# A two-layer decoder on 8 cores: the second attention's query matrix is loaded after the state-space output

## What was changed

One wait is added in SyncE's program. w_q is now issued only once TensorE has finished y; its target, its size and its place in the order of the queue stay. All other code is the same.

```diff
             get(sp, "w_k")
             get(sp, "w_v")
             sp.wait_ge(mm["xtok"], NK)
             sp.wait_ge(mm["G"], 2)
+            sp.wait_ge(mm["y"], 1)
             get(sp, "w_q")
             sp.wait_ge(mm["WVO"], 4)
             get(sp, "w_o2")
```

## The program it belongs to

```python
x = _layernorm(x + L0_attn(x))                  # state-space mixer: projection, conv, scan, out projection
x = _layernorm(x + L0_xattn(x, ctx, seg))       # latent attention with rotary keys, 16 heads
x = _layernorm(x + L0_ffn(x))                   # gate/up/down weights looked up in a 16-entry table
x = _layernorm(x + L1_attn(x))                  # S4D convolution
x = _layernorm(x + L1_xattn(x, ctx, mask))      # second attention
x = _layernorm(x + L1_ffn(x))                   # fp8-rounded product
```

```python
q = (hidden_states @ Wq + bq).reshape(b, s, 16, 128).transpose(0, 2, 1, 3)   # Wq: 256 x 2048 f32, 2 MB
k = (encoder_hidden_states @ Wk + bk)...        # 4 key/value heads
v = (encoder_hidden_states @ Wv + bv)...
q, k = _rmsnorm(q, qn_w), _rmsnorm(k, kn_w)
probs = softmax(q @ k.T * scale + attention_mask)
out = (probs @ v) @ Wo
```

## The kernel as it stood

| | |
|---|---|
| median of 3 runs | 214.98 us (214.79 to 217.06) |
| the profiled execution | 214.45 us |
| its span on the slowest core (core 4) | 212.6 us |
| spans of the eight cores | 206.7 to 212.6 us |
| busy: TensorE, VectorE, ScalarE, GpSimd | 74%, 62%, 42%, 33% |
| chain that ended last: TensorE, VectorE, ScalarE, issue, DMA | 64%, 16%, 10%, 5%, 3% |
| DMA: mean rate over the span | 91 GB/s |
| DMA queues of kind "instruction" | 0.18 MB in 11 packets, 0.05 MB in 6 packets |
| core 4, 80 to 85 us: TensorE busy, granted clock, DMA share, rate | 5.00 us, 1.00, 1.05, 291 GB/s |
| core 4, 85 to 90 us | 1.50 us, 0.82, 1.01, 273 GB/s |
| core 4, 90 to 95 us | 5.00 us, 0.50, 0.99, 285 GB/s |
| core 4, 95 to 100 us | 4.31 us, 1.00, 1.04, 165 GB/s |

### Profiler output for the unedited kernel

One profiled execution on the slowest core, in us unless ns is written; L12 is line 12 of the kernel. 1 busy time (PEld: TensorE's weight loads), 2 busy tenths in 40 slices (PEclk: granted clock), 3 DMA queues, 4 the chain that ended last, 5 costly groups with the idle time before them and its releaser, 6 DMA issues.

```text
span 212.6 us, 3689 instructions; the slowest of 8 cores (206.7 to 212.6 us)
## 1 busy us (share of the span) xinstructions
PE 158.2 (74%) x1440; PEld 113.7 (53%) x1440; DVE 131.5 (62%) x274; ACT 90.0 (42%) x179; POOL 70.0 (33%) x142
## 2 busy tenths in 40 slices
PE   0011939899089999397899976889999799999610
PEld 0001324454036579383488634487586499988500
DVE  0699999995998728475447890523635723770164
ACT  2350670599988657023212143044334722154000
POOL 2459890398498700688400030000000400000000
PEclk9999985999959999759699999969999999789975
DMA  5999979300691009999400063000000000000000
GB/s 152 269 303 341 344 201 147 72 3 0 90 159 21 0 11 288 277 270 166 83 0 3 0 247 151 0 0 3 3 0 0 0 3 2 3 2 0 0 0 25
DMA packets 4961, 19.33 MB, mean 91 GB/s; under 512 B 688, under 2 KB 1264, under 8 KB 4336
## 3 DMA queue, kind: packets, MB, share of 16 engines
q1 hardware_dynamic: 3216, 14.71, 21.9%
q0 software_dynamic: 1728, 4.39, 13.4%
HBM read 23.36 MB, written 0.13 MB: 110 GB/s over the span
## 4 chain that ended last, share of the span: by engine, by line
PE 64%; DVE 16%; ACT 10%; issue 5%; DMA 3%; SPq 0%; ACTq 0%; DVEq 0%
PE ps L425 13%; PE ps L492 11%; PE ps L457 8%; ACT arena L892 5%; DVE arena L1222 5%; PE ps L834 3%; PE ps L603 3%; DMA params<-in_early 3%; PE ps L626 2%; DVE arena L1219 2%; PE ps L566 2%; PE ps L673 2%; PE ps L548 2%; PE ps L815 2%; PE ps L698 2%
## 5 line engine op out<-in xcount | busy, mean ns | idle before, releaser
L895 ACT ACTIVATE arena<-ps 128x512 f32<-128x512 f32 (+4 forms) x33 | 14.9, 526 | 26.0 <-PE ps L434 15.0
L492 PE MATMUL ps<-arena,dmat 128*32 128x384 bf16 (+2 forms) x324 | 19.4, 379 | 6.2 <-ACT w_lut L895 5.9
L892 ACT ACTIVATE arena<-arena 128x512 f32<-128x512 f32 (+3 forms) x27 | 16.7, 632 | 13.9 <-DVE arena L1219 10.4
L457 PE MATMUL ps<-arena,cdiag 128*128 128x512 f32 x32 | 16.4, 657 | 0.5 <-ACT wql L895 0.5
L492 PEld LDWEIGHTS ps<-arena,dmat 128*32 128x32 bf16 x324 | 8.2, 102 | 14.9 <-ACT w_lut L895 6.3
L892 ACT ACTIVATE arena<-rep,consts 128x1840 bf16<-128x1840 bf16 x8 | 14.2, 1818 | 0.0
L1652 POOL TENSOR_TENSOR arena<-arena 128x512 f32<-128x512 f32 x2 | 2.9, 1464 | 34.1 <-ACT arena L892 34.1
L465 PE MATMUL ps<-wst,ones 128*128 128x1 f32 x4 | 0.9, 304 | 15.7 <-ACT arena L892 15.7
L1222 DVE TENSOR_SCALAR arena<-rep,consts 128x1536 bf16<-128x1536 bf16 (+2 forms) x19 | 11.5, 643 | 0.1
L425 PE MATMUL ps<-arena 128*128 128x512 bf16 (+3 forms) x48 | 9.6, 356 | 2.4 <-issue 1.8
L1686 POOL DMA_DIRECT2D rep<-in_idx x12 | 7.0, 590 | 12.7 <-DVE U L1222 12.7
(11 more groups left out here) (272 smaller groups left out, 419.2 us busy)
## 6 DMA issues: line engine op xcount, KB each, us to landing
w_o<-in_w_o SPq DMA_DIRECT2D x2, 2048.0 KB, 14.0
arena<-in_w_q SPq DMA_DIRECT2D x1, 2048.0 KB, 16.0
rep<-in_idx POOLq DMA_DIRECT2D x4, 384.0 KB, 14.0
rep<-in_idx POOLq DMA_DIRECT2D x4, 345.0 KB, 9.3
rep<-in_idx POOLq DMA_DIRECT2D x4, 343.0 KB, 9.7
arena<-in_w_in SPq DMA_DIRECT2D x1, 1288.0 KB, 10.7
U<-in_w_uqT SPq DMA_DIRECT2D x1, 768.0 KB, 13.1
arena<-in_w_qr SPq DMA_DIRECT2D x1, 768.0 KB, 6.7
```

The costliest lines, as they stand in the source:

```text
L457: last = mmul(ps[:, k, :].rearrange("p (b t) -> p b t", b=2), cdiag[:, DIAGS.index(c), q, :], xpre[:, c, :, q:q + S], start=(q == 0), stop ...
L492: last = mmul(ps[32 * g:32 * g + 32, bank[("w", c)], 0:w], dmat[:, 1 if signs else 0, m, p, :], plane[:, g, :], start=(m == 0 and p == 0), ...
L892: return nc.scalar.activation(out_, in_, func, **kw_)
L895: return nc.scalar.activation(out_, in_, ACT.Copy)
```

## Expected

The prediction put TensorE's stop within y on the slowest core's path: 3.0 us from the stop plus 0.8 us from the last matmuls, 214.98 - 3.8 = 211.2 us, 80% between 208.8 and 214.8 us.

## Measured

Run time went down by 0.56%.

The changed kernel takes 213.53 us (median of 20 runs) against 214.79 us for the kernel before in the same comparison. The ratio is 0.9944, 95% interval 0.9916 to 0.9971: faster by 0.6%, about 1.2 us, where 3.8 us were forecast. One of the 20 executions, of 227.74 us, ran with a whole die slowed down and is not in the ratio.

What follows compares the result with a forecast made beforehand.

Steps and rivals of the forecast that it cites:

- The stop as late instructions: State-space output y: TensorE's idle after 162 matmuls, 3.50 us on core 4, looks like instructions arriving late behind full DMA engines.
- What sets the end of the stop: Within y on core 4: loads through near 86 us rather than 89 us, stop shrinking from 3.50 to about 0.5 us.
- The clock behind the stop: Last 26 matmuls of y on core 4, run at granted clock 0.5: about 0.8 us instead of 1.60 us.
- What is on the path: From y over VectorE and ScalarE to the transposed y: length hardly touched by TensorE's clock, so the 3.8 us counts.
- No harm from the later w_q: w_q load, moved behind y: lands near 103 us, before its reader near 169 us, so adds no wait.
- The rival: After y: w_q beside the third index load (1.5 MB) delays instructions or table planes up to 5 us, giving 216.5 us.

## Looking back

### Why the prediction was wrong

The direction was right and so was late instructions as the nature of the stop. What ends the stop, and with it the size, was not: 211.2 us was predicted, a gain of 3.8 us, and the change gave about 1.2 us.

- **The stop as late instructions.** TensorE stands for 1.7 to 3.5 us after 162 matmuls of the state-space output y; the prediction took this for instructions that arrive late behind data. It holds. One 16 KB packet of an instruction queue starts just before the stop or within it, takes 0.9 to 1.6 us, and TensorE goes on 1.3 to 1.5 us after its end. With w_k, w_v and w_q all moved behind y the packet starts 1.8 us after y's start on core 4 instead of 5.4 us, and no core stops.
- **What sets the end of the stop: the step that failed.** The prediction took the stop to end when the data in flight are through: with w_q gone the loads left beside y (w_qr2, w_f, w_k and w_v) would be through near 86 us, where the stop had ended near 89 us, and 3.0 us were taken off it. The stop shrank by 1.3 us on core 4, from 3.50 to 2.23 us, and in the mean by 0.5 us, from 2.53 to 2.01 us. The loads were through about when forecast: on core 4 the last of their packets started 4.7 us after y did, which is the forecast 86 us. But the stop does not end there, as TensorE goes on 2.5 us after the instruction packet starts, and that packet had never waited for w_q to get through.
- **The main cause** of the small gain: the instruction packet waits for the data issued ahead of it, and that is w_k and w_v, not w_q. They are issued about 3 us before y starts; w_q is issued within 0.2 us of its start. With w_k and w_v alone moved behind y and w_q left beside it, the mean stop is 0.34 us and the time 210.3 us against 214.34 us, although the engines stay full with w_q. With w_q alone moved, which is the change, 2.01 us of the stop remain. The forecast read "the DMA engines are full" as the cost, when what counts is what stands ahead in them. Nor did w_v get through 3 us sooner: on core 4 it landed 9.6 us after its issue, where it had taken 10.8 us. The packet itself started 4.1 us after y's start in the mean, where it had started after 4.6 us; that is the stop's 0.5 us, and with the clock behind it most of the gain that was measured.
- **The clock behind the stop.** The last matmuls of y were to go from 1.60 to 0.8 us. In the kernel before, the granted clock was 0.5, the level of 1.2 GHz, once they ran on core 4; in the changed kernel it still fell there, and they took 1.59 us. On five cores, whose stops are 1.3 to 1.8 us or, on core 0, 3.1 us, they took 0.91 us; core 0 kept a granted clock of 1.00 (88 to 92 us), so the length of the stop alone does not decide it. As a mean over the cores this part fell from 1.37 to 1.07 us, so the term was 0.3 us.
- **What is on the path.** From the end of y to the transposed y takes 6.4 us before and 6.2 us after in the mean, as forecast, and so the 0.9 us that y itself lost (8.8 to 7.9 us) reach the end: from the start of y to the end of a core is 1.1 us less.
- **No harm from the later w_q.** It held. w_q landed near 110.5 us on core 4 and not near 103 us, still far ahead of its reader near 169 us. The rival that GpSimd's third load of table indices, which starts together with w_q, would cost up to 5 us did not come; one core of the changed kernel has a new stop of 1.5 us in its weight steps, and with w_q moved on to where the DMA engines are idle that stop is gone, at the same time (ratio 0.9929 against 0.9944).

The forecast 211.2 us was met by a different change: the kernel with w_k, w_v and w_q behind y took 211.06 us against 215.67 us. There y lasts 5.4 us, 3.4 us less than before. As a mean over the cores 0.2 us of that is given back up to the transposed y, where VectorE rather than TensorE now ends the wait for y, and 0.6 us behind it, which leaves 2.5 us from the start of y to a core's end. The slowest core, which sets the time, had the longest stop before (3.50 us) and gained more: its span in the profiled executions fell by 3.8 us, that of the mean core by 2.3 us.

### What to carry to other kernels

A stop of TensorE in "issue", at the same instruction on every core but of different length, can be a late block of instructions. Look for the one instruction packet in the trace, then at the loads that were issued ahead of it: move those away from dense runs of short instructions first. What is issued at or behind its time matters little: 2 MB of it left a mean stop of 0.34 us here. A full DMA share by itself says neither that a packet is late nor which load makes it so.

### What the runs showed of the hardware

- A 16 KB instruction packet is delayed by data issued well before it, and little by data issued at about its own time. Counted from y's start it started after 1.1 to 1.8 us with 0.25 MB of w_f ahead, after 1.2 to 2.2 us with 1.0 MB (w_qr2 and w_f), after 1.3 to 2.8 us with w_q's 2 MB issued at y's start as well, and after 3.2 to 5.6 us with w_k and w_v ahead, as they drained. In each case about as much data had started moving as had been issued ahead of y. When exactly the packet is asked for, the trace does not show. The Trainium skill, "DMA: Bandwidth & Descriptors", section "Queues, rings and completion order", says that each engine goes round-robin between its queues, a packet at a time. By that rule the packet should not have to wait for all of an older load; on the four cores of the changed kernel where the end of the data could be read, it ran with the last of w_k and w_v. The measurement decides here, and why it is so was not tried.
- The packet takes 0.9 to 1.6 us, and on every core of the kernel before and of the changed kernel TensorE's next matmul starts another 1.3 to 1.5 us after its end. What fills that time the trace does not show.
- Not every "issue" time is of this kind. A stop of 1.81 us ahead of the product o0 has the same length on all cores in all kernels, whatever was moved; what it waits for was not looked into.
